# Early router fold, logits searched in PSUM, the sum of y first, and unread TensorE products at the waits of the steps

## The chip, the core and the metric

The kernel runs on one core of one Trainium2 chip. A core has TensorE (matrix products into PSUM), VectorE, ScalarE, GpSimd, and SyncE, which here only issues transfers; 16 DMA engines move the data. The metric is the device time of one execution in microseconds. The profile is one execution; its span runs from its first to its last instruction, and the run's own time is a little longer.

## The reference

There are 16 batches of 128 tokens of 128 channels. In short:

```
c   = x @ W_base.T + b_base + 2 * sum_e cond[b,e] * (x @ As[e].T) @ Bs[e].T
q, k, v = c @ Wq.T, c @ Wk.T, c @ Wv.T ;  a = sigmoid(c @ Wg.T)     (16 heads of 8)
h_t = a_t[:,None] * h_(t-1) + k_t[:,None] * v_t[None,:] ;  y_t = q_t @ h_t
x1  = x + layernorm(y) @ Wo.T
e   = argmax(cond[b])                       one expert for each batch
hid = silu(x1 @ W_up[e].T + b_up[e]) * (x1 @ W_gate[e].T + b_gate[e])
z   = hid @ W_down[e].T + b_down[e]
logits = z @ router_w.T ;  the two best of 8 experts for each token, softmax of the two
out = x1 + sum_k weight_k * (gelu(z @ w1[k].T + b1[k]) @ w2[k].T + b2[k])
```

## The kernel before, in words

The 16 batches form four groups g of four (`GB`), 512 tokens each. The program has two parts: steps p = 0 to 3, one for each group, and 39 jobs of 128 routed rows. Each engine's order is written out by hand; engines meet at semaphores only.

In step p TensorE works on three groups at once (loop at L942). For group p + 1 it forms the decay gate (`gate_q`, L814, into bank B_A) and q (B_Q); for group p + 2 the projections `project_h`, `project_base`, `project_c` and `project_vk`; for group p it sums y over the heads' rows (`reduce_y`, L821, whose first half ran in the step before), transposes it (`y_T`), mixes the heads (`mix_heads`), transposes x1 (`x1_T`), and runs for each batch `up_gate` (L834) and `down` (L854). `ranks_of(p - 1)` counts the tokens ahead of each for every expert, in bank B_W.

VectorE (L683) scans the eight pieces of a state (`scan`, L576) and multiplies each by q (`times_q`) for group p + 1, and between them takes the norm's statistics (`norm_stats`, L597), the residual (`residual`), the hidden products (`hidden`), the search for the two best (`best_two`, `places_of_best`, `choose`) and the slots (`place`, L652) of the group before. GpSimd forms k times v of each piece (`key_value`, L331), adds a constant to the rows of x (`add_beta`) and scatters the routed rows (`scatter`, L345): group 0's scatter stands ahead of the products for group 3. ScalarE copies results out of PSUM and forms sigmoid, root and SiLU; in the order after `take_y` come the weights and values of the rows of the group before (`row_weights`, `row_values`).

Names that the change touches. `router_of_down` (L866) multiplies every down matrix (`wdd`, one load of 1 MB at L274) by the router matrix into B_W: 16 products with 8 columns, two passes each; ScalarE copies them into columns 128 to 135 of `wd` (L496). So one product of `down` with 136 columns gives z and the logits; `take_c` (L434) copies both into `c_sb`, where `best_two` reads the logits. `lb_row` holds the router's share of the bias. B_ROW are two banks, the first of which takes the ups and the down of batch 0 of a group.

The jobs (from L979) read the routed rows by expert, and the last part adds both results of a token to x1.

## Time and profile before

| | us |
|---|---|
| median of 3 runs | 257.02 |
| lowest and highest | 256.57 and 258.67 |
| the profiled execution's own time | 257.27 |
| its span | 255.4 |
| TensorE products, busy | 187.0 (73%) |
| VectorE, busy | 133.4 (52%) |
| GpSimd, busy | 115.4 (45%) |
| ScalarE, busy | 100.9 (39%) |
| mean granted TensorE clock | 0.851 |

Busy shares are averages over parts with different limits. The steps take somewhat over half the span, and in them every engine waits for others at places; for each place the timeline of an engine shows start, duration, line and, in brackets, how long it was idle before and who released it. The granted clock is 1.00 at 2.4 GHz and 0.50 at 1.2 GHz.

### The profile page before, as it was taken

What the parts mean: (1) busy time and instruction counts of PE and PEld (TensorE: products, weight loads), DVE (VectorE), ACT (ScalarE), POOL (GpSimd) and SP (SyncE); (2) the same over time, 40 slices, a digit from 0 to 9 for tenths busy, and PEclk for the clock granted to TensorE, in tenths of its full rate; (3) what the DMA queues carried; (4) which work ended last, traced back from release to release, by engine and by line L of the source; (5) the groups of instructions that cost most, each with busy time, mean ns of one, the idle gap of its engine ahead of it and who ended that gap; (6) DMA issues with size and microseconds to landing.
All of it is one profiled execution on the core that took longest, in us unless ns stands there. A gap on an engine that the chain in (4) does not pass through costs nothing.

```text
span 255.4 us, 5703 instructions
## 1 busy us (share of the span) xinstructions
PE 187.0 (73%) x1258; PEld 147.5 (58%) x1259; DVE 133.4 (52%) x466; ACT 100.9 (39%) x271; POOL 115.4 (45%) x116
## 2 busy tenths in 40 slices
PE   0897398799995993398497001999999999999500
PEld 0242124697454852285395001989899999999400
DVE  0349928970459799978513800233434444444126
ACT  2344035311374254213734400455555655556100
POOL 5028395098306893560272470054444554455600
PEclk9999769795597998589779655799999999999965
DMA  5535599599604990110010253376575756664168
GB/s 138 204 102 164 178 292 375 161 270 327 287 0 145 272 359 19 33 54 1 9 48 29 63 159 100 113 194 189 175 200 158 235 166 196 195 202 142 31 235 258
DMA packets 27805, 41.36 MB, mean 162 GB/s; under 512 B 4195, under 2 KB 13160, under 8 KB 27401
## 3 DMA queue, kind: packets, MB, share of 16 engines
q1 hardware_dynamic: 21280, 30.79, 38.7%
q10 hardware_dynamic: 4172, 6.06, 7.8%
q0 software_dynamic: 2336, 4.31, 5.2%
q8 instruction: 8, 0.13, 0.2%
q14 instruction: 9, 0.07, 0.1%
HBM read 34.18 MB, written 7.42 MB: 163 GB/s over the span
## 4 chain that ended last, share of the span: by engine, by line
PE 55%; DMA 14%; DVE 12%; issue 7%; ACT 3%; SPq 3%; POOL 3%; ACTq 1%; POOLq 0%; DVEq 0%
PE bank L997 12%; PE bank L1006 11%; PE bank L846 8%; PE bank L858 4%; DMA xr<-x_rows 4%; DMA w1j<-w 3%; DVE state L582 2%; DMA state<-mixed 2%; PE bank L828 2%; DMA x_sb<-xT 2%; POOL routed L351 2%; SPq L258 2%; PE bank L863 2%; PE bank L798 2%; DVE x L617 2%
## 5 line engine op out<-in xcount | busy, mean ns | idle before, releaser
L514 ACT ACTIVATE state<-bank,small_sb 128x128 f32<-128x128 f32 x156 | 44.5, 368 | 50.3 <-PE bank L997 46.1
L375 POOL DMA_INDIRECT mixed<-state,jidx x39 | 38.3, 981 | 51.3 <-DVE state L762 49.3
L351 POOL DMA_INDIRECT routed<-rows,slot x32 | 31.5, 985 | 44.6 <-DVE slot L666 23.9
L335 POOL TENSOR_TENSOR state<-state,k_sb 128x512 f32<-128x512 f32 x29 | 35.8, 1267 | 17.8 <-DMA state<-v_rows 17.8
L997 PE MATMUL bank<-state,w1j 128*128 128x128 f32 x312 | 42.9, 282 | 1.0 <-DMA w1j<-w 1.0
L1006 PE MATMUL bank<-w,state 128*128 x312 | 41.7, 277 | 0.1
L997 PEld LDWEIGHTS bank<-state,w1j 128*128 128x128 f32 x312 | 39.6, 199 | 1.3 <-ACT state L514 1.3
L582 DVE TENSOR_TENSOR_SCAN state<-bank,state 128x512 f32<-128x512 f32 x32 | 39.0, 1217 | 0.2
L1006 PEld LDWEIGHTS bank<-w,state 128*128 128x128 f32 x312 | 37.9, 192 | 0.6 <-issue 0.3
L761 DVE COPY jidx<-state 128x1 uint32 (+1 forms) x39 | 6.0, 154 | 43.9 <-PE bank L1008 42.6
L846 PE MATMUL bank<-x1T,wug 128*128 128x128 f32 x128 | 23.8, 344 | 5.7 <-ACT x1T L427 5.7
L846 PEld LDWEIGHTS bank<-x1T,wug 128*128 128x128 f32 x128 | 21.1, 249 | 9.4 <-issue 9.4
L986 PE MATMUL bank<-small_sb,state 128*128 128x128 f32 x39 | 11.5, 294 | 17.6 <-DMA state<-routed 17.6
L589 DVE TENSOR_TENSOR prod<-state,bank 128x512 f32<-128x512 f32 x32 | 21.0, 669 | 0.0
L750 DVE COPY state<-bank 128x128 f32<-128x128 f32 x39 | 11.1, 284 | 16.7 <-PE bank L986 15.0
L986 PEld LDWEIGHTS bank<-small_sb,state 128*128 128x128 f32 x39 | 5.7, 146 | 18.5 <-issue 17.1
L432 ACT ACTIVATE silu_sb<-bank 128x256 f32<-128x256 f32 x16 | 6.1, 383 | 22.8 <-PE bank L849 22.8
L858 PE MATMUL bank<-wd,hid 128*128 x64 | 13.7, 345 | 0.5 <-ACT wd L496 0.5
L762 DVE TENSOR_SCALAR state<-bank,state 128x128 f32<-128x128 f32 x39 | 13.6, 349 | 0.0
L625 DVE TENSOR_TENSOR hid<-silu_sb,bank 128x256 f32<-128x256 f32 x16 | 6.6, 414 | 12.9 <-ACT silu_sb L432 12.9
L798 PE MATMUL bank<-x_sb,wf 128*128 128x512 f32 x8 | 6.9, 960 | 6.3 <-DMA x_sb<-xT 6.3
L858 PEld LDWEIGHTS bank<-wd,hid 128*128 128x128 f32 x64 | 10.2, 223 | 0.8 <-issue 0.6
(138 smaller groups left out, 248.7 us busy)
## 6 DMA issues: line engine op xcount, KB each, us to landing
state<-v_rows SPq DMA_DIRECT2D x29, 256.0 KB, 5.0
w1j<-w SPq DMA_DIRECT2D x21, 256.0 KB
w1j<-w ACTq DMA_DIRECT2D x18, 256.0 KB
wug<-w_upgate SPq DMA_DIRECT2D x16, 256.0 KB, 6.7
state<-routed SPq DMA_DIRECT2D x39, 65.0 KB
w<-w SPq DMA_DIRECT2D x1, 2048.0 KB, 10.2
v_rows<-v_sb SPq DMA_DIRECT2D x4, 256.0 KB, 2.0
wdd<-w_down_d SPq DMA_DIRECT2D x1, 1024.0 KB, 8.9
```

What stands on the lines that cost most here:

```text
L335: pool.tensor_tensor(state[:, g % 2, e, :], state[:, g % 2, e, :], k_sb[:, grp(g)], ALU.mult).then_inc(S["kv_ready"], 1)
L351: pool.indirect_dma_start(out=routed, out_offset=bass.IndirectOffsetOnAxis(ap=slot[:, g % 2, i, k:k + 1], axis=0), in_=rows[:, g % 2, i, k ...
L375: pool.indirect_dma_start(out=mixed, out_offset=bass.IndirectOffsetOnAxis(ap=jidx[:, r:r + 1], axis=0), in_=res[:, r, :], in_offset=None, ...
L514: last = act.activation(actT[:, r, c * P:(c + 1) * P], J_H[r][:, c * P:(c + 1) * P], ACT.Gelu, bias=b1[:, bass.ds(e * FC + c, 1)])
L582: dve.tensor_tensor_scan(st, B_A[:, :], st, 0.0, ALU.mult, ALU.add).then_inc(S["scanned"], 1)
L589: dve.tensor_tensor(prod[:, e, :], state[:, g % 2, e, :], B_Q[:, :], ALU.mult).then_inc(S["prod_ready"], 1)
L762: dve.tensor_scalar(res[:, r, :], J_O[r][:, 0:P], meta[:, 1:2], None, ALU.mult).then_inc(s_put_res[r], 1)
L846: pe.matmul(bank[:, c * P:(c + 1) * P], wug[:, half * GB + n, c * P:(c + 1) * P], x1T[:, n * P:(n + 1) * P], start=(c == 0), stop=False, s ...
L858: pe.matmul(bank[:, 0:CW], hid[:, r, c * P:(c + 1) * P], wd[:, bass.ds(e * 2 + c, 1), :].rearrange("p k c -> p (k c)"), start=(c == 0), st ...
L986: pe.transpose(J_X[:, 0:P], jin[:, r, 0:P], ident).then_inc(S["pe_jx"], 1)
L997: last = pe.matmul(J_H[r][:, c * P:(c + 1) * P], w1j[:, r, c * P:(c + 1) * P], jT[:, r, :], start=(c == 0), stop=(c == FC - 1), skip_group ...
L1006: pe.matmul(J_O[r][:, 0:P], actT[:, r, c * P:(c + 1) * P], w2[:, bass.ds(e * (FC * P) + c * P, P)], start=(c == 0), stop=False)
```

## The change

1. `wdd` is loaded among the first transfers, ahead of the last part of x, and `router_of_down` runs ahead of `reduce_y(0, 0)`; ScalarE's copy of it moves ahead of the steps.
2. `down` is split: z goes to columns 0 to 127 of its bank, the logits of batch n to eight columns of B_W (`logits_of(n)`). VectorE searches them there, as soon as the product is done; `c_sb` loses its eight columns. TensorE waits for `placed` before it writes the first logits of a group.
3. In a step the second half of `reduce_y` and `gate_q(g, 1)` go ahead of `project_h`, and VectorE runs `scan(g, 1)` ahead of `norm_stats(p)`.
4. `idle_products` are bf16 products of the constant tile `ones` with 384 columns, into columns 128 to 511 of B_ROW[0] or B_W, which nobody reads. 14 stand behind the first `reduce_y`, and in each step 3 behind the gate, 4 ahead of `mix_heads`, 6 or 8 ahead of `x1_T`, 4 behind it, 3 ahead of every `down`, and 3 more ahead of `y_T` in the last two steps: 140 in all.

```diff
@@ sync: first loads @@
             sp.dma_start(small_sb[:, :], small).then_inc(S["s_small"], 16)
+            sp.dma_start(wdd[:, :], w_down_d).then_inc(S["s_wdd"], 16)
             sp.dma_start(x_sb[:, 2 * GT:NT], xT[:, 2 * GT:NT]).then_inc(S["s_x2"], 16)
...
             spread_v(1, None)
-            sp.dma_start(wdd[:, :], w_down_d).then_inc(S["s_wdd"], 16)
             load_rows(0)
@@ names @@
-        c_sb = sb("c_sb", [P, GB, CW])
+        c_sb = sb("c_sb", [P, GB, P])
...
+        def logits_of(n):
+            return B_W[:, (GB + 2 + n) * E:(GB + 3 + n) * E]
@@ scalar: take_c @@
-                if g:
-                    act.wait_ge(S["ranked"], g)
-                act.activation(c_sb[:, n, :], bank[:, 0:CW], ACT.Copy).then_inc(S["c_ready"], 1)
+                act.activation(c_sb[:, n, :], bank[:, 0:P], ACT.Copy).then_inc(S["c_ready"], 1)
@@ vector @@
             def best_two(g):
-                dve.wait_ge(S["c_ready"], g * GB + GB)
+                dve.wait_ge(S["pe_c"], g * GB + GB)
                 for n in range(GB):
-                    last = dve.max(top[:, n, :], c_sb[:, n, P:CW])
+                    last = dve.max(top[:, n, :], logits_of(n))
...
                 scan(g, 0)
+                scan(g, 1)
                 norm_stats(p)
-                scan(g, 1)
@@ tensor: down @@
+                lg = logits_of(n)
+                if n == 0 and g:
+                    pe.wait_ge(S["placed"], g)
                 for c in range(2):
-                    pe.matmul(bank[:, 0:CW], hid[:, r, c * P:(c + 1) * P],
-                              wd[:, bass.ds(e * 2 + c, 1), :].rearrange("p k c -> p (k c)"),
+                    w_of_c = wd[:, bass.ds(e * 2 + c, 1), :].rearrange("p k c -> p (k c)")
+                    pe.matmul(bank[:, 0:P], hid[:, r, c * P:(c + 1) * P], w_of_c[:, 0:P],
                               start=(c == 0), stop=False, skip_group_check=True)
+                    pe.matmul(lg, hid[:, r, c * P:(c + 1) * P], w_of_c[:, P:CW],
+                              start=(c == 0), stop=False, skip_group_check=True)
+                pe.matmul(lg, ones_f[:, :], lb_row[:, bass.ds(e * E, E)],
+                          start=False, stop=True, skip_group_check=True)
                 pe.matmul(bank[:, 0:P], ones[:, :], brow[:, bass.ds(e * P + BDO, P)],
-                          start=False, stop=False, skip_group_check=True)
-                pe.matmul(bank[:, P:CW], ones_f[:, :], lb_row[:, bass.ds(e * E, E)],
                           start=False, stop=True, skip_group_check=True).then_inc(S["pe_c"], 1)
@@ tensor: steps @@
+            def idle_products(bank, n):
+                for _ in range(n):
+                    pe.matmul(bank[:, P:GT], ones[:, :], ones[:, :].unsqueeze(1).broadcast_to([P, GB - 1, P]),
+                              start=True, stop=True, skip_group_check=True)
...
+            router_of_down()
             reduce_y(0, 0, True)
+            pe.wait_ge(S["lb_ready"], 1)
+            idle_products(B_ROW[0], 14)
 
             for p in range(NG):
                 g, n = p + 1, p + 2
+                if p:
+                    pe.wait_ge(S["c_ready"], (p - 1) * GB + 1)
                 if g < NG:
                     gate_q(g, 0)
+                idle_products(B_ROW[0], 3)
+                reduce_y(p, 1, False)
+                if g < NG:
+                    gate_q(g, 1)
                 if n < NG:
                     if n == 2:
                         pe.wait_ge(S["s_x2"], 16)
                     project_h(n)
-                reduce_y(p, 1, False)
-                if g < NG:
-                    gate_q(g, 1)
-                if n < NG:
                     project_base(n)
+                else:
+                    idle_products(B_ROW[0], 3)
                 y_T(p)
                 if n < NG:
                     project_c(n)
                 if p:
                     ranks_of(p - 1)
+                idle_products(B_ROW[0], 4)
                 mix_heads(p)
                 if n < NG:
                     project_vk(n, 0)
                     project_vk(n, 1)
+                idle_products(B_ROW[0], 6 if n < NG else 8)
                 x1_T(p)
+                idle_products(B_ROW[0], 4)
...
                 if p == 0:
-                    router_of_down()
                     pe.wait_ge(S["wdr_ready"], 1)
-                    pe.wait_ge(S["lb_ready"], 1)
                     pe.wait_ge(S["s_ugd"], 16)
+                else:
+                    pe.wait_ge(S["placed"], p)
                 for i in range(GB):
+                    idle_products(B_W, 3)
                     down(p, i, reg[i])
```

TensorE's order from the products ahead of step 0 to `project_base` in it, as the difference of the two programs (- before, + after; L874 is the fold, L828 `reduce_y`, L914 an unread product, L817 and L819 the gate and q, L798 and L801 `project_h` and `project_base`):

```order
+L949 MATMUL bank<-wr,wf 128x128
+L874 MATMUL bank<-small_sb,wdd 128x8 x16
 L828 MATMUL bank<-prod,small_sb 32x512 x4
+L914 MATMUL bank<-ones 128x384 x14
 L817 MATMUL bank<-xc,wr 128x512
-L798 MATMUL bank<-x_sb,wf 128x512
+L914 MATMUL bank<-ones 128x384 x3
 L828 MATMUL bank<-prod,small_sb 32x512 x4
 L819 MATMUL bank<-xc,wr 128x512
+L798 MATMUL bank<-x_sb,wf 128x512
 L801 MATMUL bank<-x_sb,wf 128x512
```

The fold now stands ahead of the first `reduce_y`, 14 unread products stand ahead of the gate, and `project_h` has moved behind the second `reduce_y` and q.

One down projection on TensorE in the kernel before (an ISA row computes an address from a register):

```order
L858 ISA
L858 MATMUL bank<-wd,hid 128x136
L858 ISA
L858 MATMUL bank<-wd,hid 128x136
L861 ISA
L861 MATMUL bank<-brow,ones 128x128
L863 ISA
L863 MATMUL bank<-lb_row,ones_f 128x8
```

The same in the changed kernel, from the row behind its three unread products (L914):

```order
L862 ISA
L862 MATMUL bank<-wd,hid 128x128
L864 ISA
L864 MATMUL bank<-wd,hid 128x8
L862 ISA
L862 MATMUL bank<-wd,hid 128x128
L864 ISA
L864 MATMUL bank<-wd,hid 128x8
L866 ISA
L866 MATMUL bank<-lb_row,ones_f 128x8
L868 ISA
L868 MATMUL bank<-brow,ones 128x128
```

Each half of the hidden tile now makes two products, of 128 and of 8 columns, and the bias of z comes last.

VectorE's order at the start of step 0's work on group 1 in the kernel before (L594 zeroes the cut gate columns, L582 is a scan, L600 to L608 the norm's statistics):

```order
L594 MEMSET bank 128x4
L582 SCALAR_TENSOR_TENSOR state<-bank,state 128x512
L600 BN_STATS bst<-bank 128x6 x4
L606 BN_AGGR mv<-bst 128x2 x4
L608 TENSOR_SCALAR var<-mv 128x4
L582 SCALAR_TENSOR_TENSOR state<-bank,state 128x512
```

And in the changed kernel:

```order
L594 MEMSET bank 128x4
L582 SCALAR_TENSOR_TENSOR state<-bank,state 128x512 x2
L600 BN_STATS bst<-bank 128x6 x4
L606 BN_AGGR mv<-bst 128x2 x4
L608 TENSOR_SCALAR var<-mv 128x4
L589 TENSOR_TENSOR prod<-state,bank 128x512
```

The second scan has moved ahead of the statistics; the rest keeps its order.

## Rows read from the trace of the kernel before

**Rows 1.** The page, part 2: clock and DMA share in 40 equal slices, tenths

```profile
PEclk9999769795597998589779655799999999999965
DMA  5535599599604990110010253376575756664168
```

**Rows 2.** Windows: stretch, us and (count) per engine, then the clock

```profile
29.20:35.90 6.70, 4.58 (x10) 1.38 (x12) 4.53 (x7) 0.58 (x1) 5.23 (x5) 0.50 0.88 270
...
56.50:70.00 13.50, 13.03 (x43) 8.62 (x46) 4.04 (x20) 3.27 (x7) 8.81 (x8) 0.50 0.90 312
...
100.90:111.00 10.10, 5.74 (x27) 4.99 (x27) 9.64 (x22) 3.49 (x6) 5.58 (x6) 0.50 0.11 34
...
124.80:131.50 6.70, 4.43 (x21) 3.98 (x22) 1.13 (x4) 2.63 (x4) 4.24 (x5) 0.50 0.10 34
131.60:141.70 10.10, 7.36 (x67) 6.41 (x65) 3.42 (x23) 4.96 (x12) 3.52 (x4) 1.00 0.09 28
```

**Rows 3.** Timeline of TensorE: start us, us, line, tiles, count [idle before]

```profile
26.86 1.07 PE L828 MATMUL bank<-prod,small_sb 128*32 128x512 f32 x8 [0.74 <-DVE prod L589]
31.32 2.08 PE L817 MATMUL bank<-xc,wr 128*128 128x512 f32 x2 [3.40 <-DVE state L582]
...
46.07 1.97 PE L846 MATMUL bank<-x1T,wug 128*128 128x128 f32 x8 [1.53 <-ACT x1T L427]
...
52.39 1.11 PE L846 MATMUL bank<-x1T,wug 128*128 128x128 f32 x8
53.34 0.39 PE L849 MATMUL bank<-ones,brow 128*128 128x128 bf16 x4
53.56 4.30 PE L869 MATMUL bank<-small_sb,wdd 128*128 128x8 f32 x32
58.33 1.27 PE L858 MATMUL bank<-wd,hid 128*128 x4 [0.47 <-ACT wd L496]
...
65.66 2.08 PE L817 MATMUL bank<-xc,wr 128*128 128x512 f32 x2
```

**Rows 4.** Timeline of TensorE, down projections of step 1

```profile
89.03 0.73 PE L858 MATMUL bank<-wd,hid 128*128 x4
...
90.06 0.73 PE L858 MATMUL bank<-wd,hid 128*128 x4
```

**Rows 5.** Timeline of VectorE, steps 1 and 2

```profile
73.16 0.89 DVE L600 BATCH_NORM_STATS2 bst<-bank 128x6 f32<-128x128 f32 x4 [3.41 <-PE bank L897]
...
93.51 4.25 DVE L642 TENSOR_TENSOR wdiff<-top 128x4 f32<-128x4 f32 x1
...
98.22 1.22 DVE L582 TENSOR_TENSOR_SCAN state<-bank,state 128x512 f32<-128x512 f32 x1
...
103.75 1.13 DVE L617 SCALAR_TENSOR_TENSOR x<-bank,rstd,xr 128x128 f32<-128x128 f32 x4
...
105.92 0.66 DVE L589 TENSOR_TENSOR prod<-state,bank 128x512 f32<-128x512 f32 x1
...
119.48 0.37 DVE L634 MAX8 top<-c_sb 128x8 f32<-128x8 f32 x4 [0.28 <-ACT c_sb L439]
```

**Rows 6.** Timeline of ScalarE: the copies of group 0's rows

```profile
75.39 1.14 ACT L445 ACTIVATE rows<-c_sb 128x512 f32<-128x512 f32 x2
```

**Rows 7.** Timeline of VectorE, the last search for the best two

```profile
138.99 0.37 DVE L634 MAX8 top<-c_sb 128x8 f32<-128x8 f32 x4 [3.46 <-ACT c_sb L439]
```

**Rows 8.** Timeline of GpSimd: first scatter, and the products for group 3

```profile
77.83 1.06 POOL L351 DMA_INDIRECT routed<-rows,slot  x1 [10.85 <-DVE slot L666]
...
87.89 9.84 POOL L335 TENSOR_TENSOR state<-state,k_sb 128x512 f32<-128x512 f32 x8
```

**Rows 9.** Waits: engine and line waited for, us in total, times, longest

```profile
PE bank L876 <- DVE x L617: 6.5, 4, 3.0
...
PEld bank L863 <- issue: 3.2, 16, 0.3
```

**Rows 10.** DMA issues: tiles, queue, KB each, us to landing

```profile
wdd<-w_down_d SPq DMA_DIRECT2D x1, 1024.0 KB, 8.9
```

More of the change, by code:

```diff
@@ L444, in row_values @@
                 for k in range(TOPK):
-                    last = act.activation(rows[:, g % 2, :, k, 0:P], c_sb[:, :, 0:P], ACT.Copy)
+                    last = act.activation(rows[:, g % 2, :, k, 0:P], c_sb[:, :, :], ACT.Copy)
                 last.then_inc(S["rows_ready"], 1)
@@ L473, in _ @@
             act.activation(lb_row[:, :], B_ROW[0][0:1, 0:E * E], ACT.Copy).then_inc(S["lb_ready"], 1)
+            act.wait_ge(S["pe_wdr"], 1)
+            act.activation(wd[:, :, P:CW], B_W[:, 0:2 * E * E].rearrange("p (k r) -> p k r", r=E),
+                           ACT.Copy).then_inc(S["wdr_ready"], 1)
             for g in range(NG):
@@ L493, in _ @@
                     silu(g, n)
-                if g == 0:
-                    act.wait_ge(S["pe_wdr"], 1)
-                    act.activation(wd[:, :, P:CW], B_W[:, 0:2 * E * E].rearrange("p (k r) -> p k r", r=E),
-                                   ACT.Copy).then_inc(S["wdr_ready"], 1)
                 for n in range(GB):
@@ L639, in places_of_best @@
                 for n in range(GB):
-                    last = dve.max_index(place_of[:, n, :], top[:, n, :], c_sb[:, n, P:CW])
+                    last = dve.max_index(place_of[:, n, :], top[:, n, :], logits_of(n))
                 last.then_inc(S["ranked"], 1)
```

## Prediction

> **What bounds the kernel now.** I read the granted clock of the page first, then windows of the stretches where it changes, then the timelines of TensorE, VectorE and GpSimd up to 160 us, and followed who starts whom. The span has three parts. Four steps, one for each group of four batches, end when VectorE has searched the last logits at 138.99 [rows 7]; a gap of some 19 us in which TensorE does nothing follows; then come the jobs. The change touches the steps alone, so what it gains must show in the instant of that last search, and all behind it only shifts.
>
> In the steps TensorE's clock falls again and again: of the page's slices ahead of 140 us some ten stand below 9 [rows 1]. The four longest stretches at 0.50, the lower of its two levels (1.2 GHz), hold 4.58, 13.03, 5.74 and 4.43 us of matmul time, 27.8 together [rows 2]. At 2.4 GHz this would take 13.9 less, about the upper bound for what the unread products can win, since some of it isn't on the path.
>
> The path is: sums, weights and products on TensorE up to the four down projections; `ranks_of` and `place` on VectorE; then GpSimd. GpSimd scatters group 0 from 77.83 and multiplies group 3's state from 87.89 to 97.73 [rows 8]. VectorE's `wdiff`, four elements a partition, shows 4.25 us from 93.51 and ends with GpSimd's last product (97.76 against 97.73) [rows 5, 8]. So from the slots of group 0 to the scans of group 3 (the first at 98.22 [rows 5]) the path runs over GpSimd, 97.73 - 77.83 = 19.9 us that no clock of TensorE shortens.
>
> **Front: router fold and 14 products.** The fold (32 passes) costs 4.30 us, 53.56 to 57.86, its last 1.4 at the lower clock [rows 2, 3], which makes about 0.11 a pass at the upper level and 0.17 at the lower. Ahead of `reduce_y(0,0)` it starts where TensorE fell idle, 26.86 - 0.74 = 26.1, takes some 3.9 (fewer of its passes at the lower level), and ends at 30.0. It doesn't hide: VectorE had released the sum at 26.86 and scan 8 released the gate at 31.32 [rows 3]. The fold feeds eight columns a pass, and behind such a fold the clock fell at 56.5 [rows 2]; before, it also fell at 29.2. I take it to fall again. Then `reduce_y(0,0)` costs 1.9 instead of 1.07, to 31.9. One unread product is three times the columns of a bf16 product of L849, of which four take 53.56 - 53.34 = 0.22 [rows 3]: 3 x 0.055 = 0.165 at 2.4 GHz, 0.33 at 1.2. Fourteen cost 2.3 to 4.6; 2.6 when most run at the upper level, to 34.5. `gate_q(1,0)` then ends at 35.4; before, 31.32 + 2.08 = 33.4. So the front loses 2.0.
>
> From there at full clock: 3 products 0.5, sum 1.0, the second gate, `project_h` and `project_base` 0.87 each (half of L817's 1.87 from start to start at the lower level: 65.66, or 31.32 + 2.08 less its overlap), y transposed at 39.9 (0.45); `project_c` 0.87, 4 products 0.65, `mix_heads` 1.1 (eight passes, as in an up), v and k 1.75, 6 products 1.0: 45.2. Transposes (0.65) and the wait for ScalarE's copy and the register loads (1.4 of the 1.53 in the row of 46.07) take 2.05: `up_gate(0,0)` starts at 47.25, before at 46.07 [rows 3]. Here the 6 products cost about 1.0, because k ends behind x1; the waits that they are meant for sum to 6.5 us in four steps [rows 9]. The earlier load of wdd (1024 KB, 8.9 us to landing [rows 10]) costs nothing: the DMA engines stand nearly idle around 11 to 14 us (the low digit of rows 1), and its user comes at 26.1; landing later than that would delay the fold one for one. It takes 0.6 us of SP's issue and 1 MB from the busy stretch behind 30 us.
>
> **Ups and downs.** One `up_gate` at full clock is 53.56 - 52.39 = 1.17 [rows 3]. Four and `reduce_y(1,0)` at 1.0: 47.25 + 5.7 = 52.95. The fold is gone from here, and its copy and wait. A down cost (65.66 - 58.33) / 4 = 1.83 at 1.2 GHz and 90.06 - 89.03 = 1.03 at 2.4 [rows 3, 4]. Splitting it adds four weight loads with eight columns each, at the fold's 0.11 at full clock: less the 0.03 of columns that left the wide passes, 1.03 + 0.44 - 0.03 = 1.44; three products before it, for which nothing waits in these rows, cost 0.5 more. So 1.94, and four 7.75. Bounds: 1.8 each if the products cover gaps between the parts; 2.3 if the two further register-based operands cost 0.2 each, as the row of L863 does (3.2 us in 16) [rows 9]. Does the clock hold in them? Downs of 1.03 went through at 1.00 in the last window of [rows 2], and a new one has a like share of wide products. I assume it holds. The first step's downs end at 60.7, 5.0 ahead of 65.66.
>
> **Step 1.** VectorE searches PSUM and saves ScalarE's copy, 0.3. The sum goes ahead of `project_h`, and `scan(g,1)` fills the 3.41 us in which VectorE waited for y [rows 5]. From the downs' end: gate 0.9, 3 products 0.5, sum 1.0, second gate, h and base 2.6, y_T 0.45; norm statistics at 66.1, before 73.16 [rows 5]. `place` is a scan nearer to them than before, so that ScalarE's copies of the rows, whose way over `project_c`, root and xc isn't shortened, come last: they ended at 76.53, 3.4 behind the statistics' start [rows 6]; with 4 products and ranks ahead I take 3.6, so 69.7. The scatter started 1.3 behind them, when the slots were last; I take 1.0, so 70.7: 7.1 ahead of 77.83 [rows 8]. The release of VectorE is then 70.7 + 19.9 = 90.6. TensorE in the meantime: `up_gate` at 73.7 (6 products cost 0.9 here), 5.7, downs 7.75, so 87.15, and the search is done at 88.1. The dearer downs are hidden by 2.5 us; were that cover gone, each us would count.
>
> **Steps 2 and 3.** Residual of step 2 ends at 90.6 + 7.15 (97.73 to 104.88 [rows 5]) = 97.75; up to the first `up_gate` 2.1; two of them 2.35; `reduce_y(3,0)` waits for three scans and three products with q (1.22 + 0.66 a pair, less 0.17 of overlap [rows 5]: 5.1) until 102.9, then 1.0; two ups 2.35, downs 7.75: 114.0. Before, from 97.73 to the search at 119.48 went 21.75; now 23.4. Of 7.1 us 5.5 are left; I take off 0.4 for a fall in TensorE's remaining wait for the statistics, where 4 products don't fill 3 us. Step 3: sum and norm keep this; four ups at full clock win 1.6 of the former stretch at 0.50 [rows 2]; downs lose 7.75 - 4.1 = 3.6, the skipped copy returns 0.3, PSUM reads cost 0.2. 5.1 + 1.6 - 3.6 + 0.3 = 3.4 ahead of 138.99.
>
> **Sum.** 255.4 - 3.4 = 252.0 of span; with the profiled run's 257.27 - 255.4 = 1.87 around it 253.9. The median shown is 257.02, 0.25 under that run: 253.6.
>
> **One rule weighed.** The rows show `wdiff` held through several GpSimd products, 4.25 us against 9.84 / 8 = 1.23 each, and free when the series ended [rows 5, 8]; the sum goes by that. The Trainium skill (SBUF — State Buffer, Who interferes with whom) has GpSimd and a VectorE operation with two SBUF inputs take a shared port pair for one whole instruction, the other blocking. By it alone VectorE would come free sooner, and the time would be down to 252.0; it is the third rival.
>
> **Rivals.**
> - *Filled better than I say* (0.22): the clock survives the fold (14 products 2.3, the front 1.5 better), and a down costs 1.8. Two steps' downs on the path behind 90.6 give 1.1, the first step's 0.5: 253.6 - 3.1 = 250.5. For it: the first 2.9 us of the fold ran at the upper level. Against it: the clock at 56.5.
> - *Operands dear* (0.18): a down costs 2.3; 4 x 0.35 in steps 0, 2 and 3 is 4.2, so 257.8; with half of it 255.7. For it: the gaps in L863's rows [rows 9]. Against: 3 products ahead give the sequencer 0.5 us.
> - *GpSimd lets VectorE in between products* (0.03): the search done at 88.1, three operations with two SBUF inputs wait for at most one product each, so VectorE resumes between 89.0 and 90.6, up to 1.6 sooner: 252.0 to 253.6. Against it: the 4.25.
> - *GpSimd's other products* (0.08): `add_beta` of groups 2 and 3 meets `choose(0)` and holds VectorE for two products, 2.5 us: 256.1. Against it: `wdiff` of group 0 would be ready at 61.7, while GpSimd's eight products of group 2 keep it busy to about 60, and the adds wait for loads behind those.
> - *Slower* (0.11): the clock falls inside the downs, 7.75 us long now. A down at 1.2 GHz costs 1.83 + 4 x 0.17 + 3 x 0.33 = 3.5, 1.56 more than mine. From the third such down on the path the gain of 3.4 is gone; all four of one step give 259.8, all twelve of steps 0, 2 and 3 give 272. For it: behind the fold alone the clock fell. Against: wide products between, a like share as in the downs that ran at 1.00.
> - *The clock returns little* (0.03): my sum takes some 9 us from it (3.2 in the downs of step 0, about 2 in its ups, 2 and 1.6 in those of steps 2 and 3). If only 2.6 came back, 260.0. Against it: 1.83 and 1.03 for the same down [rows 3, 4]. The Trainium skill (TensorE: Matmul & The Clock Gate, Part 1) puts the ramp's penalty at under 1% of a typical span, which here would be 2.6 us.
>
> **Numbers.** My own forecast holds 0.35, with a range of 252.2 to 255.2. Some 1% is what a measurement of this kernel can tell: 254.45 below, 259.6 above. Faster: 0.27 of mine, 0.22, 0.03, and 0.04 of the dear operands, 0.56. Within: 0.08 of mine, 0.12 of the dear operands, 0.08, and 0.01 of the slower rival, 0.29. Slower: 0.10, 0.03, and 0.02 of operands dearer still, 0.15. The range, 250.0 to 258.0, leaves out the two clock rivals (0.14) and the ends of the others.
>
> **What would show it.** Fold at 26 to 30 and the clock down near 29; `gate_q(1,0)` ending at 35 to 36; a down of 1.9 to 2.0 with three products; norm statistics of step 1 at 66; scatter at 70.7 and `wdiff` ending at 90.6; searches at 114.4 and 135.6; clock 0.9 or more from 47 to 135. Wrong if a down is over 2.3, if the clock is at 0.5 in them, or if `wdiff` does not end with GpSimd's products.

## The result, and the profile after

The changed kernel took 254.58 us in the median (252.90 to 256.52, 20 runs), the kernel before 256.50 (254.44 to 258.84) on the same chip: a ratio of 0.9929 (95%: 0.9901 to 0.9957). The forecast was 253.6. The gain is real and below one per cent. The medians count every execution and the ratios only the fast ones, those within 1.5% of their kernel's fastest, so a ratio need not be the quotient of two medians.

Both kernels were profiled a second time, since single instants move by up to some 2.5 us from execution to execution, a part of it already ahead of the steps. So instants stand below as distances from one product of the front, the last ahead of the first sum of y (L939 before, L949 after; the expectations call it the first project_v). It starts at 25.63 and 24.72 in the two profiles before, at 24.41 and 25.32 in the two after.

| us behind that product | before, two profiles | after, two profiles | forecast |
|---|---|---|---|
| first `up_gate` of step 0 | 20.4, 20.6 | 21.9, 23.5 | 21.6 |
| search of step 0 | 40.5, 39.7 | 35.0, 36.6 | 35.1 |
| norm statistics of step 1 | 47.5, 46.7 | 40.6, 42.2 | 40.5 |
| first scatter | 52.2, 51.3 | 45.0, 46.5 | 45.1 |
| `wdiff` of step 1 ends | 72.1, 71.3 | 64.9, 66.5 | 65.0 |
| search of step 2 | 93.9, 92.9 | 87.9, 89.5 | 88.8 |
| last search | 113.4, 112.4 | 108.7, 110.3 | 110.0 |
| last search to job 0 | 18.9, 18.8 | 19.2, 19.2 | as before |
| job 0 to the end | 97.5, 98.1 | 99.7, 99.9 | as before |

The forecast's instants are those of the prediction less 25.63. The steps gain 3.4 us in the mean, 112.9 to 109.5, which is the forecast; the jobs give 2.0 of it back, and the way to them 0.3. The two profiles of one kernel lie 1.0 and 1.6 us apart at the last search, so the agreement to a tenth is luck.

The page of the changed kernel, clock and DMA, beside [rows 1]:

```profile
PEclk9999889999999997999997556999999999999965
DMA  6946697599359900100110452665656566663078
```

Of some ten slices below 9 ahead of 140 us four are left. TensorE's front, beside [rows 3] (start, us, line, tiles, count):

```profile
24.73 3.64 PE L874 MATMUL bank<-small_sb,wdd 128*128 128x8 f32 x32
...
29.30 4.13 PE L914 MATMUL bank<-ones 128*128 128x384 bf16 x14
33.27 1.02 PE L817 MATMUL bank<-xc,wr 128*128 128x512 f32 x2
...
46.34 1.15 PE L846 MATMUL bank<-x1T,wug 128*128 128x128 f32 x8 [0.88 <-ACT x1T L430]
...
52.21 0.65 PE L914 MATMUL bank<-ones 128*128 128x384 bf16 x3
52.70 0.38 PE L862 MATMUL bank<-wd,hid 128*128 x2
...
53.96 0.49 PE L914 MATMUL bank<-ones 128*128 128x384 bf16 x2
```

The fold is now at 24.73 and takes 3.64. The fourteen products take 33.27 - 29.30 = 3.97. The first down, with its three products, goes from 52.21 to 53.96: 1.75. The windows show the clock (us of the stretch; busy us and count of TensorE's products, its weight loads, VectorE, ScalarE and GpSimd; granted clock; DMA share; GB/s): 0.67 in the mean from 28.30 to 33.40, and 1.00 through every stretch of ups and downs:

```profile
28.30:33.40 5.10, 5.10 (x24) 2.24 (x24) 2.92 (x5) 0.28 (x1) 4.12 (x4) 0.67 0.93 271
...
52.20:59.30 7.10, 7.10 (x61) 6.42 (x58) 4.23 (x6) 1.21 (x4) 7.10 (x7) 1.00 1.05 321
...
85.30:98.90 13.60, 10.70 (x57) 5.26 (x56) 13.18 (x43) 6.80 (x12) 6.59 (x7) 0.87 0.25 76
...
121.00:133.10 12.10, 12.01 (x104) 11.11 (x104) 1.68 (x4) 3.03 (x8) 6.66 (x7) 1.00 0.14 45
```

VectorE in step 1, beside [rows 5]:

```profile
85.41 0.39 DVE L634 MAX8 top<-bank 128x8 f32<-128x8 f32 x4 [2.99 <-PE bank L868]
...
86.41 2.92 DVE L642 TENSOR_TENSOR wdiff<-top 128x4 f32<-128x4 f32 x1
```

And GpSimd, beside [rows 8]:

```profile
69.39 1.06 POOL L354 DMA_INDIRECT routed<-rows,slot  x1 [5.52 <-ACT rows L446]
...
79.46 9.84 POOL L338 TENSOR_TENSOR state<-state,k_sb 128x512 f32<-128x512 f32 x8
```

The scatter starts 8.4 us earlier by the clock, and `wdiff` again ends (86.41 + 2.92 = 89.33) with the series of products for group 3 (79.46 + 9.84 = 89.30).

### The profile page after: what moved, and what is told of

It is laid out like the page before. It is cut to its first block, busy times and chain, and to the rows that moved or that the text cites. A ratio compares the mean times of both kernels' runs of the same rounds, so it can differ in the third digit from the quotient of the medians.

```text
span 251.9 us, 6135 instructions
## 1 busy us (share of the span) xinstructions
PE 200.1 (79%) x1462; PEld 157.4 (62%) x1463; DVE 132.1 (52%) x466; ACT 101.1 (40%) x271; POOL 115.5 (46%) x116
## 4 chain that ended last, share of the span: by engine, by line
PE 66%; DVE 10%; DMA 8%; issue 6%; SPq 5%; POOL 2%; ACT 1%; POOLq 0%; ACTq 0%
PE bank L1027 12%; PE bank L1018 12%; PE bank L914 7%; PE bank L846 6%; PE bank L862 3%; PE bank L828 3%; DMA state<-mixed 2%; DVE state L582 2%; DMA state<-routed 2%; PE bank L866 2%; POOL routed L354 2%; DMA x_sb<-xT 2%; PE bank L798 2%; PE bank L1007 2%; PE bank L805 2%
## 5 line engine op out<-in xcount | busy, mean ns | idle before, releaser
L582 DVE TENSOR_TENSOR_SCAN state<-bank,state 128x512 f32<-128x512 f32 x32 | 38.7, 1216 | 0.2
L914 PE MATMUL bank<-ones 128*128 128x384 bf16 x140 | 31.3, 350 | 0.0
L1007 PE MATMUL bank<-small_sb,state 128*128 128x128 f32 x39 | 11.6, 299 | 19.4 <-DMA state<-routed 19.4
L914 PEld LDWEIGHTS bank<-ones 128*128 128x128 bf16 x140 | 13.4, 104 | 12.0 <-issue 8.2
L846 PE MATMUL bank<-x1T,wug 128*128 128x128 f32 x128 | 18.2, 285 | 2.8 <-ACT x1T L430 2.2
L846 PEld LDWEIGHTS bank<-x1T,wug 128*128 128x128 f32 x128 | 15.5, 191 | 6.9 <-issue 6.8
L1007 PEld LDWEIGHTS bank<-small_sb,state 128*128 128x128 f32 x39 | 5.7, 146 | 21.3 <-issue 19.6
L440 ACT ACTIVATE c_sb<-bank 128x128 f32<-128x128 f32 x16 | 4.4, 277 | 23.2 <-PE bank L868 23.2
```

The source lines that it names most:

```text
L582: dve.tensor_tensor_scan(st, B_A[:, :], st, 0.0, ALU.mult, ALU.add).then_inc(S["scanned"], 1)
L846: pe.matmul(bank[:, c * P:(c + 1) * P], wug[:, half * GB + n, c * P:(c + 1) * P], x1T[:, n * P:(n + 1) * P], start=(c == 0), stop=False, s ...
L914: pe.matmul(bank[:, P:GT], ones[:, :], ones[:, :].unsqueeze(1).broadcast_to([P, GB - 1, P]), start=True, stop=True, skip_group_check=True)
L1007: pe.transpose(J_X[:, 0:P], jin[:, r, 0:P], ident).then_inc(S["pe_jx"], 1)
```

## The experiments

Each kernel's last search and first `up_gate` are again given behind the same product of the front.

**1. The two kernels again.** No edit.

> The kernel before, profiled once more, as a control. The profiles of before and after show the last search 5.9 us earlier (138.99 to 133.10), the first job's transpose 5.7 earlier (157.92 to 152.25), but the span only 3.5 shorter. Theory A (the rest of the jobs varies from run to run): the time from the last search to the end of the span, 116.4 in the first profile of before, comes out anywhere from 116 to 119. Theory B (the change makes the jobs slower): it stays at 116 to 117 here, and at 118 to 119 in every kernel with the change. The time itself: 255.5 to 257.5.

> The changed kernel once more, on the same chip as the other three. Ratio to before 0.990 to 0.996. Theory A: from the last search to the end 116 to 119. Theory B: 118 to 119 again. The last search at 132.5 to 134.5, a down with its three products 1.75 us apart.

Measured: before 255.94, ratio 0.9994 (0.9961 to 1.0028); after 254.86, ratio 0.9948 (0.9910 to 0.9985). The jobs take 99.9 once more in the changed kernel, and 98.1 in the one before, so this isn't chance of one profile.

**2. No products at all.**

```diff
-                for _ in range(n):
+                for _ in range(0):
```

> The change without any of the 140 unread products; fold, split downs, search in PSUM and order stay. My theory (the clock pays in the steps: ups at 1.2 GHz cost 0.8 more each, the fold makes the clock fall): granted clock 0.5 in about 35 of the 110 us of steps, the products' own 23 us of TensorE time gone; last search 3 to 6 us later than with them (136 to 139), time 256 to 259, ratio to before 1.00 to 1.01. Rival (the order and the fold bring the gain, the products only pay for themselves): last search at 132 to 134 and ratio 0.985 to 0.995.

Measured: 251.34 us, ratio 0.9837 (0.9780 to 0.9893); last search at 106.6. My theory fell. All products together cost the changed kernel about 3 us. Without them the clock does fall from the last down of step 1 on and in the ups of steps 2 and 3, as said; but the ups and downs of step 0 run at full clock without a single product, from 44.84 on.

**3. None ahead of the downs.**

```diff
                 for i in range(GB):
-                    idle_products(B_W, 3)
                     down(p, i, reg[i])
```

> The change without the three products ahead of each down (48 of 140). No wait stands there in the trace of after, so they cost 0.49 us each time. My theory: the clock holds without them, a down takes 1.27, and on the path lie those of steps 0, 2 and 3: 3 x 4 x 0.49 = 5.9 us less, last search at 127 to 128.5, ratio to before 0.968 to 0.975. Rival (they hold the clock in the downs, whose eight-column passes keep TensorE thinly used): clock at 0.5 in parts of the downs and of what follows, a down 2.0 or more, last search at 133 or later, ratio 0.990 or more.

Measured: 251.51 us (247.67 to 256.81), ratio 0.9726 (0.9651 to 0.9801), last search at 103.8, as my theory had it but for the clock. A down takes 1.32. In step 1 the clock falls ahead of the last of them, to 0.50, and in the other steps it holds:

```profile
80.55 0.23 PE L868 MATMUL bank<-brow,ones 128*128 x1
80.62 0.70 PE L862 MATMUL bank<-wd,hid 128*128 x2
...
81.40 0.77 PE L862 MATMUL bank<-wd,hid 128*128 x2
```

It is hidden there, because `wdiff` then waits for GpSimd's series anyway (84.19 + 3.62 = 87.81; the series 77.95 + 9.83 = 87.78). Together with the second run, by single profiles: the 92 other products return 106.6 - 103.8 = 2.8 us, the 48 ahead of the downs cost 108.7 - 103.8 = 4.9, or 6.5 against the second profile. The times alone don't show the 2.8: the medians are 251.34 and 251.51, and the intervals of the ratios overlap. The 48 they do show (0.9801 against 0.9901, the nearer ends).

**4. The products alone**, in the kernel before (same places and numbers, and the waits that guard the banks which they write).

```diff
+            idle_products(B_ROW[0], 14)
...
                 for i in range(GB):
+                    idle_products(B_W, 3)
                     down(p, i, reg[i])
```

> The kernel before with all 92 + 48 unread products of the change, and nothing else of it (136-column down, late router fold, old order of sums and scans). Theory A (what the runs without products suggest): the clock's return is worth little on the path, since its two longest low stretches lie where another engine or a wait decides; the products cost what they take. The last search comes 112 to 115 us behind the first project_v (before 112.4 to 113.4), and the time is 255 to 259, ratio 0.995 to 1.01. Theory B (the prediction's sum, some 9 us from the clock): search at 104 to 107 behind that start, 248 to 251 us. Beside it the jobs: if code for products costs about 2 us there, job 0 to the end takes 99.5 or more here as in the changed kernel; if it is the change's new order, 97.5 to 98.1 as before.

Measured: 256.87, ratio 0.9999 (0.9961 to 1.0038); last search at 111.7; job 0 to the end 97.7. Alone they are worth nothing that shows, though the mean clock rises from 0.851 to 0.911. At the front, with no fold ahead, the clock stays at 1.00 and the fourteen take 2.45 us, inside the wait for the scan. Behind the late fold it is otherwise:

```profile
51.71 4.45 PE L869 MATMUL bank<-small_sb,wdd 128*128 128x8 f32 x32
56.52 1.14 PE L909 MATMUL bank<-ones 128*128 128x384 bf16 x3 [0.37 <-ACT wd L496]
57.46 1.11 PE L858 MATMUL bank<-wd,hid 128*128 x4
...
59.13 1.14 PE L909 MATMUL bank<-ones 128*128 128x384 bf16 x3
...
61.54 0.66 PE L909 MATMUL bank<-ones 128*128 128x384 bf16 x3
...
62.97 0.66 PE L909 MATMUL bank<-ones 128*128 128x384 bf16 x3
...
64.39 1.13 PE L817 MATMUL bank<-xc,wr 128*128 128x512 f32 x2
```

The clock falls behind the fold, and the first downs run low: 2.61 and 2.41 from one to the next with their products, then 1.43 and 1.42. From the first product at 56.52 to the gate at 64.39 go 7.87 us; the four downs before took 65.66 - 58.33 = 7.33 without any [rows 3]. The jobs' 2 us do not come with the products' code either.

**5. The down in one piece again**, with ScalarE's copy, all else as in the changed kernel.

```diff
-                    pe.matmul(bank[:, 0:P], hid[:, r, c * P:(c + 1) * P], w_of_c[:, 0:P],
...
-                    pe.matmul(lg, hid[:, r, c * P:(c + 1) * P], w_of_c[:, P:CW],
...
+                    pe.matmul(bank[:, 0:CW], hid[:, r, c * P:(c + 1) * P],
...
-                    last = dve.max(top[:, n, :], logits_of(n))
+                    last = dve.max(top[:, n, :], c_sb[:, n, P:CW])
```

> The changed kernel with the down projection's feature and logit columns in one product of 136 again, copied by ScalarE and searched from its copy; products, early fold and order stay. Theory A (the split costs more weight loads than the skipped copy returns): from down to down 1.50 to 1.60 us with three products (changed kernel 1.755), so each step's downs end 0.6 to 1.0 sooner, the search starts 0.3 to 0.6 behind the old place for the copy; last search 0.5 to 1.5 sooner, 253 to 254.3, ratio to the changed kernel 0.995 to 1.0. Theory B (the copy and its wait on ranked are what counted): last search 1 to 2 later, 255.5 to 257.

Measured: 250.39, ratio 0.9803 (0.9711 to 0.9895), last search at 104.9. From down to down, products included, 1.43 in place of 1.75. The split costs 3.8 us in the steps (108.7 to 104.9), more than theory A's numbers, and what the search in PSUM saves is ScalarE's copy of 0.28. Two downs in one piece:

```profile
54.53 0.66 PE L913 MATMUL bank<-ones 128*128 128x384 bf16 x3
55.03 0.63 PE L862 MATMUL bank<-wd,hid 128*128 x4
...
55.96 0.66 PE L913 MATMUL bank<-ones 128*128 128x384 bf16 x3
```

**6. The fold back at its late place**, all else as in the changed kernel.

```diff
-            router_of_down()
             reduce_y(0, 0, True)
...
                 if p == 0:
+                    router_of_down()
                     pe.wait_ge(S["wdr_ready"], 1)
```

> The changed kernel with the router fold and its copy back behind step 0's up projections. Theory A (the fold costs its 3.6 us wherever it stands, and so does ScalarE's copy only when late): first up 3 to 4 us nearer to the first project_v (18 to 19 us, changed kernel 21.9), downs of step 0 at the same place or up to 1 us later; time within 1 us of the changed kernel. Theory B (the early fold is a large part of the gain): downs of step 0 2 to 4 us later, behind a copy that nothing hides and with the clock down after a fold of eight-column passes; 256 to 258. Theory C (the fold is what lets the clock fall at 29 us and makes the 14 products dear): products take 2.3 to 3 us, first up 17 us behind project_v, downs 1 to 2 us sooner, 252.5 to 254.

Measured: 263.43, ratio 1.0206 (1.0108 to 1.0303): slower than before. A fell; B named the mechanism, but 263.4 is far above its range. C was right on the front: without the fold there the clock stays at 1.00 up to 38 us, and the fourteen take 2.45 in place of 3.97, with some of the wait for the scan left behind them; but its times fell. First up at 19.6, search of step 0 at 43.2 (changed kernel 35.0), last at 118.9. The front, the downs with their products, and what follows them, in the timeline of TensorE:

```profile
27.65 2.45 PE L915 MATMUL bank<-ones 128*128 128x384 bf16 x14
31.12 1.12 PE L818 MATMUL bank<-xc,wr 128*128 128x512 f32 x2 [1.02 <-DVE state L583]
...
58.72 1.17 PE L915 MATMUL bank<-ones 128*128 128x384 bf16 x3
59.68 0.63 PE L863 MATMUL bank<-wd,hid 128*128 x2
...
61.93 1.17 PE L915 MATMUL bank<-ones 128*128 128x384 bf16 x3
...
68.34 2.02 PE L818 MATMUL bank<-xc,wr 128*128 128x512 f32 x2
...
75.60 0.60 PE L903 MATMUL bank<-small_sb,y_sb 128*128 128x128 f32 x4
```

The windows of the stretch:

```profile
56.00:60.00 4.00, 4.00 (x19) 3.45 (x17) 0.00 (x0) 0.28 (x1) 4.00 (x4) 0.50 1.08 367
60.00:64.00 4.00, 4.00 (x20) 3.61 (x20) 0.00 (x0) 0.28 (x1) 3.00 (x3) 0.50 1.05 423
```

The clock stands at 0.50 through all four downs, 3.21 each (61.93 - 58.72), where the changed kernel takes 1.75: 5.8 us. It is still low behind them: from the gate to the transposes of y go 75.60 - 68.34 = 7.26 us, in the changed kernel 64.39 - 59.22 = 5.17, another 2.1. The fold and the wait for its copy take 4.06 (51.49 to 55.55), and the first up comes only 2.3 sooner for it.

**7. Without the fourteen.**

```diff
             pe.wait_ge(S["lb_ready"], 1)
-            idle_products(B_ROW[0], 14)
```

> The changed kernel without the fourteen products behind the first sum of y. They ran 4.0 us there, most at 0.50. Theory A (they delay the first gate's product and warm nothing that would not be warm anyway): the first up 19.5 to 20.5 us behind the first project_v (changed kernel 21.9), last search 1.5 to 2.5 sooner, ratio to the changed kernel 0.990 to 0.995, 252 to 253.3. Theory B (they bring the clock back for sums, h, base, c, v and k): those run at 0.50 up to the first up, 22 to 24 us behind project_v, time 254.5 to 256.5.

Measured: 254.30, ratio 0.9903 (0.9865 to 0.9940), last search at 109.5, first up at 21.8. Against the changed kernel's 0.9929 nothing can be told from the time. Nor does the first up of 21.8 against 21.9 mean that the fourteen are free, for the clock fell sooner here than in the first profile of the changed kernel: the fold took 4.66 us and not 3.57. In the second profile of the changed kernel it took 4.68:

```profile
25.64 4.75 PE L874 MATMUL bank<-small_sb,wdd 128*128 128x8 f32 x32
...
32.19 3.69 PE L914 MATMUL bank<-ones 128*128 128x384 bf16 x14
```

And in this run:

```profile
25.27 4.73 PE L874 MATMUL bank<-small_sb,wdd 128*128 128x8 f32 x32
```

Against that profile the first up comes 1.7 us sooner (23.5 to 21.8), of 3.53 that the fourteen took (32.19 to 35.72); the rest is given back by the clock of what follows (0.69 from 30 to 37 us without them). Each theory holds in part, and the numbers of neither.

**8. The early fold alone**, in the kernel before: the fold, its copy and the load of `wdd` move, nothing else.

```diff
             sp.dma_start(small_sb[:, :], small).then_inc(S["s_small"], 16)
+            sp.dma_start(wdd[:, :], w_down_d).then_inc(S["s_wdd"], 16)
...
+            router_of_down()
             reduce_y(0, 0, True)
```

> The kernel before with the router fold, its copy and the load of wdd moved to the places of the change, and nothing else. Theory A (the fold's place is most of the gain, since behind the late fold the downs run at 0.50): the first search comes 33 to 36 us behind the first project_v (before 39.7 to 40.5), the first step's downs run at 1.0 to 1.1 us each, the last search 107 to 109.5 behind that start (before 112.4 to 113.4), 252 to 254, ratio 0.98 to 0.99. Theory B (the sums' order and VectorE's second scan ahead of the statistics are most of it): the last search 111 to 113 behind, ratio 0.995 to 1.0.

Measured: 246.34 us, ratio 0.9625 (0.9532 to 0.9718), better than the whole change and than theory A had it, which again counted some loss at the front. Search of step 0 at 31.1, first scatter at 41.4, last search at 101.7; job 0 to the end 97.0. TensorE:

```profile
24.77 5.12 PE L868 MATMUL bank<-small_sb,wdd 128*128 128x8 f32 x32
29.82 1.94 PE L827 MATMUL bank<-prod,small_sb 128*32 128x512 f32 x8
...
44.62 1.15 PE L845 MATMUL bank<-x1T,wug 128*128 128x128 f32 x8 [1.52 <-ACT x1T L427]
...
51.05 0.68 PE L857 MATMUL bank<-wd,hid 128*128 x4
...
52.03 0.73 PE L857 MATMUL bank<-wd,hid 128*128 x4
...
55.12 1.13 PE L816 MATMUL bank<-xc,wr 128*128 128x512 f32 x2
```

The fold takes 5.05, its later passes at the lower level, and yet costs nothing at the front (first up at 20.2, before 20.4): it fills most of the 3.40 in which TensorE waited for the scan [rows 3], and the clock is back for what follows. Of the 9.4 us by which the search of step 0 comes sooner, 4.77 are the fold and the wait for its copy (58.33 - 53.56 before [rows 3]) and 3.26 the four downs (7.33 before, 55.12 - 51.05 = 4.07 here). The downs run at 52.03 - 51.05 = 0.98 to 1.03. In step 1 the limit is the same as before, reached 10 us sooner. VectorE, its search and `wdiff`:

```profile
79.87 0.37 DVE L633 MAX8 top<-c_sb 128x8 f32<-128x8 f32 x4 [0.27 <-ACT c_sb L439]
...
80.84 4.92 DVE L641 TENSOR_TENSOR wdiff<-top 128x4 f32<-128x4 f32 x1
```

GpSimd, first scatter and series, 75.89 + 9.84 = 85.73 against 80.84 + 4.92 = 85.76:

```profile
65.84 1.06 POOL L351 DMA_INDIRECT routed<-rows,slot  x1 [1.96 <-DVE slot L665]
...
75.89 9.84 POOL L335 TENSOR_TENSOR state<-state,k_sb 128x512 f32<-128x512 f32 x8
```

**9. Order and early fold, one-piece down, no products** (runs 2 and 5 together).

> The changed kernel with the 136-column down and ScalarE's copy searched again, and all unread products gone: early fold and new order alone. Theory A (order and fold carry the gain, the split costs 0.29 us a down): last search 103 to 105.5 us behind the first project_v (with the split and without products 106.6), 249 to 251, ratio 0.97 to 0.98. Theory B (without products the clock falls and downs at 1.83 come back in two or more steps): 107 to 110, ratio 0.985 to 1.0.

Measured: 249.97, ratio 0.9771 (0.9674 to 0.9867), as theory A had it; last search at 103.0 against 101.7 in run 8, from which it differs by the order of sums and scans (and by the waits that the change adds on TensorE, at none of which its timeline shows it idle). The new order gains nothing that shows in the steps, and here the jobs take 99.6. The medians lie 3.6 us apart, but the intervals overlap (0.9674 to 0.9718), so a cost of the order is likely and not shown.

**10. One-piece down, products elsewhere only** (3 and 5 together), **and then in steps 2 and 3 only**.

```diff
-            idle_products(B_ROW[0], 14)
...
-                idle_products(B_ROW[0], 4)
+                idle_products(B_ROW[0], 4 if p > 1 else 0)
...
-                idle_products(B_ROW[0], 6 if n < NG else 8)
+                idle_products(B_ROW[0], 0 if n < NG else 8)
```

> The changed kernel with the 136-column down again and none of the 48 products ahead of downs; the other 92 stay. Theory A (the two add: split 3.5 us over three steps, down products 5): a down costs 1.03 to 1.1, last search 100 to 102 us behind the first project_v (changed kernel 108.7), 246.5 to 248.5, ratio 0.958 to 0.97. Theory B (short downs without products let the clock fall in the next sums): 103 to 105, ratio 0.97 to 0.98, so not better than either alone.

> As the one before, and the products of steps 0 and 1 gone too (fourteen, three, four, six, four): only steps 2 and 3 keep theirs. Theory A (in steps 0 and 1 the clock stands anyway from the first up on, and the products only delay): last search 98 to 101 us behind the first project_v, first up 19 to 20 (changed kernel 21.9), 245 to 247.5. Theory B (they bring the clock back for the first step's ups and downs): first up and downs at 0.50, last search 102 to 105, 248.5 to 251.

Measured: 245.67, ratio 0.9616 (0.9540 to 0.9693), last search at 100.4; and 245.00, ratio 0.9565 (0.9494 to 0.9637), last search at 100.9. Both are faster than either kernel; among these two and run 8 the intervals overlap. Theory A held in both in its last searches and its ratios or times, not in the first up of the second, 21.0. The last one keeps 44 products, all in the steps in which runs 2 and 9 show ups at the lower level.

## Why the prediction was right, and where it was not

The range held, and the forecast lay 1.0 us below the measured median; as a ratio it was 253.6 / 257.02 = 0.987, and 0.993 was measured, about half the gain. The range of 250.0 to 258.0 also holds the time before, so that it held says little. The gain stayed inside one per cent, where 0.56 stood on more.

**The steps: right.** The seven instants of the table lie within 1.1 us of the mean of the two profiles. The path by way of the scatter, GpSimd's products and `wdiff` held in all fourteen profiles: from the first scatter to the end of `wdiff` 19.9 to 20.0 us, in run 8 too (65.84 to 85.76).

**Sizes inside them.** The fourteen products cost 3.97, not 2.6: the clock fell at 29 as forecast, and their mean clock was 0.57, so that some 3.4 of their 3.97 us lay behind the fall, close to the bound of 4.6. A down with its products took 1.75 (forecast 1.94, bounds 1.8 to 2.3), 1.27 without them; the two further operands cost nothing that shows. The 0.19 by which it is cheaper is 0.8 in a step, and the dearer front, 1.1 in the mean, took it back: that the two errors cancel is luck. The last sum of the steps names 0.2 for reads from PSUM and leaves it out, with it 3.2; the four searches took 0.39 from PSUM and 0.37 from SBUF. A pass of the fold at the lower level is nearer to 0.22 than to the 0.17 of the prediction: at the upper level all 32 take 3.57 (28.30 - 24.73 above), and 4.30 with 1.4 us at the lower leaves some 6 or 7 passes there.

**The clock's worth: the right total from the wrong cause.** The sum counted some 9 us from the clock and 3.2 of it in step 0's downs. The clock did return there; but run 8 has it with no product at all (downs at 1.03), and run 4 has the products without it (two of the four at 2.61 and 2.41). What holds the clock down in those downs is the fold just ahead of them: run 6 puts it back, and even three products ahead of each down stay at 0.50. That its eight-column passes are what matters isn't shown by itself; for it speaks that in step 1, without products ahead of the downs, the clock falls in the split downs (runs 2 and 3) and stays at 1.00 in the one-piece downs (runs 8, 9 and both of 10). The fold and the fourteen also work against each other: where the fold stands late, the same fourteen take 2.45 (runs 4 and 6). The Trainium skill (TensorE: Matmul & The Clock Gate, Part 1) puts the ramp's penalty under 1% of a typical span. In run 6 the low clock behind the late fold costs 5.8 and 2.1 us, 3% of its span of 262.6; it is a fall in mid kernel and not the ramp at its start, so it shows only that the figure does not carry over to such falls. On the other side, raising the mean clock from 0.851 to 0.911 in run 4 brought nothing that shows, as the rival *the clock returns little* would have it for products.

**Who earned and who spent.** One chain of runs, last search behind the front's product: before 113.4; with the early fold 101.7 (-11.7, the second profile of before gives -10.7); with the new order 103.0 (+1.3); with the split 106.6 (+3.6); with the 92 products 103.8 (-2.8); with the 48 ahead of the downs 108.7 or 110.3 (+4.9 or +6.5). Each link is a single profile, good to some 1.5 us, and that of run 3 took 247.67 with a median of 251.51, that of run 8 244.07 with 246.34; by the medians the early fold gains 9.5. The split and the 48 stand on more than one pair: the split costs 3.4 to 3.8 in three (runs 9 to 2, 5 to the changed kernel, the first of 10 to 3), the 48 cost 4.5 between the first of 10 and run 5 too, and there the 92 return 2.6 (run 9 to 10, medians 249.97 to 245.67). The +1.3 of the order is within the noise. My own terms contained this: 5.0 gained in step 0 after 3.6 for dearer downs and 1.2 for the first up make 9.8 for the fold's move, measured 9.4 (40.5 to 31.1), or 8.6 against the second profile. I added them up, and never asked what each part gives alone. My "It doesn't hide", said of the early fold, was wrong by run 8: there it lies in the wait for the scan, and the first up comes no later.

**What failed: "all behind it only shifts".** The jobs of the changed kernel take 2.0 us longer in both profiles. The jobs' starts differ from job 9 on, at waits for transfers; from the timeline of TensorE in the changed kernel:

```profile
168.91 0.22 PE L1029 MATMUL bank<-brow,ones 128*128 x1
169.91 0.33 PE L1007 MATMUL bank<-small_sb,state 128*128 128x128 f32 x1 [0.78 <-DMA state<-routed]
...
172.89 0.32 PE L1007 MATMUL bank<-small_sb,state 128*128 128x128 f32 x1 [0.58 <-DMA state<-routed]
```

The page's waits of this part put 19.4 us in 5 to `state<-routed` at the job's first transpose, 17.6 in 2 before. From job 0 to the end the four profiles with the old order take 97.0 to 98.1, the ten with the new one 97.5 to 99.9, nine of them 98.3 or more. So it doesn't need the split (run 9: 99.6 without it) nor come with the products alone (run 4: 97.7), and leans to the new order; but run 2 has that order and took 97.5, so the order alone doesn't decide it. Which transfer is late, and why, stays open; no run was aimed at it alone.

**The rivals.** *Filled better* was half right, in the price of a down alone. *Operands dear* fell: 1.27 for a split down. *GpSimd lets VectorE in between products* fell for `wdiff` of step 1, which ended with the series in every profile. *GpSimd's other products* fell for the changed kernel, where `wdiff`, `oh` and `M` of step 0 took 0.14, 0.23 and 0.19 in both profiles; it happens in kernels whose search comes sooner, where such an operation takes up to 1.1 us more (below). *Slower* has its mechanism shown in runs 3 and 6; in the changed kernel the clock held in every down with its 12 wide products a step, but at 0.49 per three these cost more than the falls they prevent. By run 3 a fall in step 1 was free.

## What to carry to other kernels

Price each part of a bundled change alone, and run the best-looking part alone: here moving one fold brought 3.8% (2.8 to 4.7) and the rest gave most of that back. A low clock is worth fighting where the stretch is on the path, and first by moving what stands ahead of the fall, here 32 passes of eight columns ahead of the downs. Unread products cost their own time, at the clock of the moment, so they belong into waits that are known to be long, never in front of work that is ready.

## What the runs showed of the hardware

- VectorE operations with two SBUF inputs fared in two ways beside GpSimd's products of 1.23 us. In step 1 `wdiff` waited until the series ended, 2.69 to 5.76 us over the profiles. In step 0 it got a turn sooner; in run 9:

```profile
57.12 0.64 DVE L644 TENSOR_TENSOR wdiff<-top 128x4 f32<-128x4 f32 x1
57.68 1.36 DVE L649 TENSOR_TENSOR oh<-small_sb,place_of 128x64 f32<-128x64 f32 x1
59.07 1.15 DVE L652 TENSOR_TENSOR M<-oh 128x32 bf16<-128x32 f32 x1
```

Here each waited for one product or less: `wdiff` ended at 57.76 with the seventh of the series (49.08 to 58.96, eight of 1.23), `oh` at 59.04 with the eighth, and `M` at 60.22 with the first of `add_beta` (58.90 to 60.18). Left alone, in steps 2 and 3, they take 0.14, 0.23 and 0.19. The rule weighed in the prediction describes step 0 and not step 1; what sets them apart is open.
- Splitting one product of 136 columns into 128 and 8 made a down 0.29 us longer (1.03 to 1.32, runs 8 and 3), with four more passes a down: 0.07 each, less than the 0.11 of a pass in the fold.
- The clock fell inside the fold of 32 passes or within 1.3 us of its end in all fourteen profiles, wherever the fold stood: in the first profile of the changed kernel at 29.5 us, in run 6 at about 55.6. Without it at the front, and with the fourteen products there, it stayed at 1.00 from 24 to 38 us (run 6).
